# Row maxima with a zero fourth part, placed by one transfer, and transposed between the products of two key blocks

## The edit

The parts get a fourth one that GpSimd fills with zeros once. With it the rows of `mx_parts`, in their order (half, part, head), lie in `stack` at one constant distance, so one DMA of 16 rows takes the place of two of 6 rows; the zero row goes to rows that were zero. The waits count one transfer for each group in place of two. In turn 2 of a stage the transposes of the group after stand between the value products of key block 1 and those of blocks 2 and 3, on TensorE and in the order that the other engines follow.

```diff
+    for k in range(2):
+        place("maxT", k, k - 1, 2)
     for k in range(K):
         if k < K - 2:
             place("weigh", (k, 0), k + 1, 0)
-            for kb in (1, 2, 3):
+            place("weigh", (k, 1), k + 1, 2)
+            place("maxT", k + 2, k + 1, 2)
+            for kb in (2, 3):
                 place("weigh", (k, kb), k + 1, 2)
-        place("maxT", k, k - 1, 2)
...
-        mx_parts = sb("mx_parts", [P, 2, 2, 3, GP, QT], BF16)
+        mx_parts = sb("mx_parts", [P, 2, 2, 4, GP, QT], BF16)
...
-        mx_rows = sb("mx_rows", [G * 3, 2, S], BF16)
+        mx_rows = sb("mx_rows", [G * 4, 2, S], BF16)
...
-            return m[0:G * 3, 0:S // 2].bitcast(BF16)
+            return m[0:G * 4, 0:S // 2].bitcast(BF16)
...
-                for half in range(2):
-                    first = half * HALF + MAX_ROW
-                    sp.dma_start(stack[first:first + 2 * STEP + 1:STEP, b, g * GP:(g + 1) * GP, 0, :],
-                                 mx_rows[half * 3 * GP:(half + 1) * 3 * GP, k % 2, :]).then_inc(max_placed[k % 2], 16)
+                sp.dma_start(stack[MAX_ROW:P:2 * STEP, b, g * GP:(g + 1) * GP, 0, :], mx_rows[:, k % 2, :])\
+                    .then_inc(max_placed[k % 2], 16)
...
+            nc.gpsimd.memset(mx_parts[:, :, :, 3], 0.0)
...
-                        act.wait_ge(max_placed[arg % 2], 16 * 2 * (arg // 2))
+                        act.wait_ge(max_placed[arg % 2], 16 * (arg // 2))
...
-                    pe.wait_ge(max_placed[k % 2], 16 * 2 * (k // 2 + 1))
+                    pe.wait_ge(max_placed[k % 2], 16 * (k // 2 + 1))
```

## The computation

```python
xn = _layernorm(x, axis=-1)
# attention
scores = jnp.einsum('bhqd,bhkd->bhqk', q, k) / jnp.sqrt(jnp.float32(hd))
scores = jnp.where(causal, scores, neg)
attn = jax.nn.softmax(scores, axis=-1)
new_attn = resid_gain * attn + skip_gain * eye[None, None] - centre_gain * uniform[None, None]
out = jnp.einsum('bhqk,bhkd->bhqd', new_attn, v)
...
# experts
dispatch = jnp.einsum('tec,td->ecd', sec_mask, tokens)
h = jax.nn.relu(jnp.einsum('ecd,edh->ech', dispatch, w1))
expert_out = jnp.einsum('ech,ehd->ecd', h, w2)
ans = jnp.einsum('tec,ecd->td', combine_weights, expert_out)
...
x = x + s * _silu(ans)
```

## The kernel as it stood

| what | value |
|---|---|
| time, median of 3 runs | 236.9 us (235.84 to 238.21) |
| profiled execution, its own time | 237.5 us |
| profiled execution, span | 235.6 us |
| mean granted TensorE clock | 0.959 |
| busy: TensorE (PE) | 205.5 us, 87% |
| busy: VectorE (DVE) | 182.5 us, 77% |
| busy: ScalarE (ACT) | 137.3 us, 58% |
| busy: GpSimd (POOL) | 104.6 us, 44% |
| chain that ended last, by engine | PE 58%, DVE 18%, POOL 8%, issue 7%, DMA 4% |
| copies of the transposed maxima, `mx_rows` (L761) | x16, 585 ns each |
| idle of ScalarE ahead of those copies | 14.9 us |

### One profiled run, no edit

The page is one execution under the profiler, slowest core; times in us unless marked ns, Lnnn a source line. Parts: engine busy times, 40 slices in busy tenths (PEclk is TensorE's granted clock), DMA queues, the critical chain, the costliest instruction groups (busy, mean ns, idle before and its releaser), DMA issues.

```text
span 235.6 us, 4892 instructions
## 1 busy us (share of the span) xinstructions
PE 205.5 (87%) x1736; PEld 117.4 (50%) x1738; DVE 182.5 (77%) x560; ACT 137.3 (58%) x269; POOL 104.6 (44%) x142
## 2 busy tenths in 40 slices
PE   5977488589599998999999989999999998887981
PEld 1455222123366655465656555656565653444561
DVE  5893969896546796789888967898888798984474
ACT  4464213563276766764767667647676764567850
POOL 8009477587571616631253134312531326777023
PEclk9999979967859999999999999999999999999998
DMA  5979301811912122495143234951420002212015
GB/s 165 291 176 258 111 33 56 198 52 32 268 39 70 32 84 91 120 235 139 19 127 95 83 91 115 221 160 19 129 86 0 5 2 59 57 48 58 13 31 147
DMA packets 28905, 23.65 MB, mean 100 GB/s; under 512 B 2657, under 2 KB 25778, under 8 KB 28850
## 3 DMA queue, kind: packets, MB, share of 16 engines
q1 hardware_dynamic: 27824, 21.26, 34.9%
q0 software_dynamic: 1024, 2.07, 3.2%
q10 hardware_dynamic: 34, 0.01, 0.0%
HBM read 13.40 MB, written 4.72 MB: 77 GB/s over the span
## 4 chain that ended last, share of the span: by engine, by line
PE 58%; DVE 18%; POOL 8%; issue 7%; DMA 4%; ACT 2%; SPq 1%; POOLq 0%; DVEq 0%; ACTq 0%
PE o_bank L954 13%; PE s_bank L910 9%; PE mi_bank L1000 8%; PE s_bank L810 5%; PE mi_bank L1010 5%; POOL slot_rows L585 5%; DVE s_bank L1153 5%; PE s_bank L882 3%; PE mi_bank L990 3%; PE mi_bank L795 2%; PE s_bank L782 2%; DMA slot_sb<-slot_rows 2%; DMA stack<-mx_rows 2%; DVE attn L1297 1%; PE mi_bank L973 1%
## 5 line engine op out<-in xcount | busy, mean ns | idle before, releaser
L730 ACT ACTIVATE probs<-s_bank 128x512 f32<-128x512 f32 x160 | 86.5, 594 | 37.0 <-PE s_bank L910 30.1
L1153 DVE CUSTOM_DVE_ANT_0 s_bank<-s_bank,causal 128x512 f32<-128x512 f32 (+1 forms) x128 | 77.8, 644 | 21.2 <-PE s_bank L810 21.0
L626 POOL TENSOR_SCALAR_AFFINE_SELECT probs<-probs 128x512 f32<-128x512 f32 x52 | 32.4, 636 | 85.2 <-ACT probs L730 85.2
L810 PE MATMUL s_bank<-stack 64*128 64x512 bf16 (+3 forms) x256 | 56.3, 313 | 5.5 <-DVE mx L1153 4.3
L910 PE MATMUL s_bank<-stack 64*128 64x128 bf16 (+3 forms) x256 | 49.5, 310 | 4.5 <-DMA stack<-mx_rows 3.1
L954 PE MATMUL o_bank<-probs,v_row 128*18 128x256 f32 (+3 forms) x512 | 41.4, 442 | 0.0
L1157 DVE TENSOR_REDUCE mx<-s_bank 128x2 f32<-128x256 f32 (+1 forms) x64 | 32.7, 553 | 1.8 <-PE s_bank L882 1.8
L910 PEld LDWEIGHTS s_bank<-stack 64*128 64x128 bf16 x256 | 15.3, 95 | 31.7 <-ACT probs L730 16.6
L810 PEld LDWEIGHTS s_bank<-stack 64*128 64x128 bf16 x256 | 19.3, 95 | 18.1 <-DVE mx L1153 12.5
L1000 PE MATMUL mi_bank<-slot_xT,w_sb 128*128 128x160 f32 x128 | 22.0, 314 | 2.2 <-DVE rest L1133 2.2
L954 PEld LDWEIGHTS o_bank<-probs,v_row 128*18 128x18 f32 x512 | 11.9, 97 | 19.4 <-issue 13.6
(11 more groups left out here) (140 smaller groups left out, 259.1 us busy)
## 6 DMA issues: line engine op xcount, KB each, us to landing
w_sb<-in_L_ffn_w SPq DMA_DIRECT2D x32, 256.0 KB, 3.2
stack<-parts SPq DMA_DIRECT2D x24, 256.0 KB, 4.4
slot_sb<-slot_rows SPq DMA_DIRECT2D x5, 256.0 KB, 5.4
result_rows<-slot_sb SPq DMA_DIRECT2D x5, 256.0 KB, 2.3
x_sb<-in_L_attn_x SPq DMA_DIRECT2D x4, 256.0 KB, 4.5
out<-w_sb SPq DMA_DIRECT2D x3, 256.0 KB, 2.3
stack<-mx_rows SPq DMA_DIRECT2D x32, 6.0 KB
slot_rows<-in_L_attn_x SPq DMA_DIRECT2D x1, 256.0 KB, 6.2
```

What stands on the lines that cost most here:

```text
L626: nc.gpsimd.affine_select(out=v, in_=v, compare_op=ALU.is_ge, fill=0.0, base=0, pattern=[[0, G], [1, P]], channel_multiplier=-1).then_inc( ...
L730: nc.scalar.activation(probs[:, k % 2, S2_ITEMS[at], :], scores_bank(n)[:, :], ACT.Exp, scale=SCALE).then_inc(s2_free, 1)
L810: mm = nc.tensor.matmul(pt[:, j * w:(j + 1) * w] if len(blocks) > 1 else pt[:, 0:w], stack[rows, b, g * GP + j, 0, qt * P:(qt + 1) * P], s ...
L1153: nc.vector.tensor_tensor_reduce(bank, bank, causal[:, S - w:S], 1.0, NEG, ALU.add, ALU.max, mx[:, k % 2, half, j, qt:qt + 1]).then_inc(s1 ...
```

## Measured

Slower: a run takes 0.59% more time than it did.

| kernel | time, median | ratio to the kernel before, 95% interval |
|---|---|---|
| before | 237.57 us (20 runs) | 1 |
| after | 238.21 us (20 runs) | 1.0059 (1.0033 to 1.0086) |

The changed kernel is slower by 0.6%: 0.0059 x 237.6 us = 1.4 us (0.8 to 2.0 us). The ratio leaves out executions more than 1.5% above the fastest of the same kernel, so it is not the quotient of the two medians, which differ by 0.64 us. The profiled execution of the changed kernel took 237.23 us with a span of 235.2 us, against 237.5 and 235.6 us before. It is one of its quicker ones, with a mean granted clock of 0.969 where the mean over its twenty executions was 0.955. So the two spans don't show the loss; stages have to be compared with stages.

The account below looks back on a forecast made before the run. It took TensorE to bound the kernel where the change acts. Terms of -1.9, +1.4 and +0.7 us summed to +0.2 us; with a chance of closer exponentials it took -0.4 us: 236.5 us, range 233.8 to 239.0 us.

Parts of the forecast that it names:

- the right wait in the right four stages: Transposes before key blocks 2 and 3: TensorE would stand 0.7 us for the split in four of fourteen stages.
- two of the four are the last ones, where the stand is hidden in the wait for the transfer: Last two stages: the wait for the split costs nothing; only the other two late stages cost, 1.4 us in all.
- the sum of "+0.2 us": Whole kernel: -1.9 us for the single transfer, +1.4 us for waits on the split, +0.7 us for broken runs of products.
- a chance that earlier copies on ScalarE let the later exponentials run closer: ScalarE after the earlier transposes: exponentials may run closer; with this chance the forecast went from +0.2 to -0.4 us.
- 1.6 us ... plus at most 0.3 us for the others: Placing transfers: one lands 0.8 us earlier, gaining 1.6 us for the last two groups, at most 0.3 us at other waits.
- The part put at 0.3 us: TensorE's waits for placing transfers other than those of the last two groups: a gain of at most 0.3 us.
- Breaking a run of products in two may cost 0.05 us in each of 14 stages.: TensorE's value products, split by the transposes after key block 1: an estimated cost of 0.7 us in all.
- The strong case against: Split late in all stages: TensorE stands 0.7 us in ten more, time about 240 us; slower by over 1% given 0.18.

## Afterwards

### Why the prediction was wrong

The prediction was 236.5 us, that is 0.4 us less than before and "likeliest no change". The measured kernel is 1.4 us slower (0.8 to 2.0 us). It had the right wait in the right four stages. What it had wrong is what hides that wait, and the last step from its sum to its forecast.

**The main cause.** TensorE waits before the transposes in four stages, because VectorE's split of the maxima ends after the products of key block 1 are done. The four new waits are 0.66, 0.66, 0.61 and 0.62 us, 2.6 us in all. With the transposes put back in just these four stages, the kernel took 2.7 us less than the whole change (about 1.6 to 3.8 us, worked out from the two intervals; ratio to the kernel before 0.9944 in place of 1.0059). With only the new order, and two transfers as before, it was 1.8 us slower than before (0.9 to 2.7 us, ratio 1.0076). With work of GpSimd moved so that the waits became 2.5 us longer, the changed kernel lost another 2.4 us (about 0.8 to 4.0 us).

**The step that failed: "two of the four are the last ones, where the stand is hidden in the wait for the transfer. That costs 2 x 0.7 = 1.4 us."** TensorE waited for the placing transfer in both late stages, 1.17 and 0.80 us. The prediction took that wait as removed, for a gain of 1.6 us, and hid the new wait in it as well; but a wait can only be spent once. The kernel before at the end of the last stage (L910 are the second scores, L954 the value products):

```profile
216.09 0.40 PE L910 MATMUL s_bank<-stack 64*128 64x512 bf16 x2 [0.80 <-DMA stack<-mx_rows]
...
217.07 1.38 PE L954 MATMUL o_bank<-probs,v_row 128*18 128x512 f32 x12
```

The kernel after in both stages (the same as L912 and L956, the transposes as L986):

```profile
202.80 0.33 PE L986 MATMUL mi_bank<-identb,mx_parts 128*16 128x128 bf16 x3 [0.61 <-DVE mx_parts L1273]
...
206.23 0.37 PE L912 MATMUL s_bank<-stack 64*128 64x512 bf16 x1 [0.29 <-ACT probs L732]
...
207.00 1.05 PE L956 MATMUL o_bank<-probs,v_row 128*18 128x512 f32 x8
...
211.51 0.33 PE L986 MATMUL mi_bank<-identb,mx_parts 128*16 128x128 bf16 x3 [0.62 <-DVE mx_parts L1273]
```

The waits for the transfer are gone and the waits for the split are there. The products of key block 0 mark a stage: from 207.38 to 217.07 us the last one took 9.69 us in the kernel before, and from 207.00 to 216.59 us it took 9.59 us in the kernel after. The kernel with the four transposes put back needed 8.80 us. The stage ahead of it took 10.56 us before, 10.49 us after and 10.10 us with the four put back. So the two last stages together gained 0.17 us, where the prediction counted 1.6 us. Against the kernel with the four transposes put back, the four late stages cost 0.53 + 0.32 + 0.39 + 0.79 = 2.0 us, and not 1.4 us in two of them.

**The last step, from the sum of "+0.2 us" to "-0.4 us".** The prediction's own sum had the right sign. It took 0.6 us off for a chance that earlier copies on ScalarE let the later exponentials run closer, with no row that priced it, and after it had said that these copies "free nothing that TensorE waits for". The runs show a gain of that size by another way, and it doesn't add to the rest. ScalarE's idle time before the copies fell from 14.9 to 9.3 us, and the stage at 81 us became 0.13 us shorter with the new order. With the new order and two transfers, TensorE's wait for the transfers in the last two stages fell from 2.0 to 0.7 us, and the two stages took 19.9 us in place of 20.25 us in spite of two new waits. That gain, too, comes out of the wait that the single transfer removes.

**The gain of the single transfer, "1.6 us ... plus at most 0.3 us for the others".** The total was about right: with the single transfer alone the kernel was 2.0 us faster (ratio 0.9916, 1.0 to 3.0 us). The last two stages gave 0.46 and 0.89 us, 1.35 in place of 1.6 us, in the kernel with the four transposes put back. The part put at 0.3 us was larger. It is the start of the kernel: the second scores wait there for the transfer (0.65 us at 42.6 us and 0.47 us at 51.1 us in the kernel before), and behind them come ScalarE's exponentials, GpSimd's masks, its scatter, and the load of the expert slots. From the first transposes of the maxima to that load it took 20.4 us in each of three kernels with two transfers, and 19.6 to 19.9 us in five with one. The products of the second group began at 68.9 to 69.7 us in the five and at 70.3 to 71.3 us in the three, but part of that is TensorE's clock. The kernel with the single transfer alone began that load at 58.73 us and the kernel before at 58.78 us. The products still lay 1.15 us apart (69.16 and 70.31 us), with a granted clock of 0.73 and 0.53 on average between 64 and 70 us. Whether the clock differs there because of the change isn't shown. In one stage the single transfer lost: see the last section.

**"Breaking a run of products in two may cost 0.05 us in each of 14 stages."** It costs nothing that can be seen. Stages with the split in time took 10.01, 10.63 and 13.48 us after, and 10.00, 10.63 and 13.48 us before. This error of 0.7 us leaned the right way and covered part of the others: without it the sum would have been -0.5 us, so its right sign was luck.

**What was right.** The split is in time in ten of fourteen stages and late in four, with a wait of 0.6 to 0.7 us. The strong case against, a wait in all stages and 240 us, did not happen.

**Put together.** -2.0 us for the single transfer and +1.8 us for the order, each alone, would give -0.2 us; together they gave +1.4 us. The traces show where they don't add. In the last two stages the single transfer gained 1.35 us (with the transposes put back), the order alone 0.37 us, and both together only 0.17 us. That is 1.55 us less than the sum of the two, as both draw on the same waits for the transfer. The intervals of the single ratios are 1 us wide to each side, so the agreement with 1.6 us is partly chance. Not all of the loss is placed: from the stage at 95 us to the products at 217 us the trace of the changed kernel is 0.95 us longer than that of the kernel before, and it had gained 0.7 us in the head and 0.13 us at 81 us. So, without what TensorE's clock made of the head, this one pair of traces shows about 0.1 us of loss in all, where the ratio gives 1.4 us. The difference stays open.

**Why the split is late in the middle stages.** GpSimd works on the low parts of the next batch at that time. The kernel before, timeline:

```profile
96.73 2.28 POOL L443 TENSOR_TENSOR parts<-rest,parts 128x512 bf16<-128x512 f32 x2 [1.27 <-ACT parts L688]
...
97.05 1.29 DVE L1157 TENSOR_REDUCE mx<-s_bank 128x2 f32<-128x512 f32 x2
...
98.38 0.65 DVE L1265 CAST mx_parts<-mx 128x16 bf16<-128x16 f32 x1
...
98.95 0.64 POOL L626 TENSOR_SCALAR_AFFINE_SELECT probs<-probs 128x512 f32<-128x512 f32 x1
...
99.07 0.55 DVE L1267 TENSOR_TENSOR mx_rest<-mx,mx_parts 128x16 f32<-128x16 f32 x1
```

The cast of 16 columns takes 0.65 us in place of 0.17 and ends at 99.03, where GpSimd's subtractions end (99.01). The next operation takes 0.55 us in place of 0.17 and ends at 99.62, where GpSimd's mask ends (99.59). The reduction at 97.05, which reads PSUM, runs beside GpSimd at 0.65 us each; the mean of all of this size is 0.69 us. With GpSimd's subtractions held back until the split was done, TensorE no longer waited before the transposes in the two middle stages, and these took 1.5 us less than in the whole change (a part of it because a transfer was no longer waited for either). The Trainium skill, page "SBUF — State Buffer", section "SBUF: two separate sides", says that VectorE and GpSimd share a pair of ports and that this pair is "an exclusive lock, not a bandwidth split": the one that comes second is blocked for the whole instruction. It says so for VectorE operations in a 2-port mode, or with two SBUF inputs against a GpSimd operation that reads SBUF. The ends that meet within 0.03 us agree; that the cast, with one input, runs in a 2-port mode is shown by no run here. In the last two stages the split is late because it starts late: its first cast began 0.26 and 0.36 us after the products of block 1, where it starts 0.30 us or more before them in all other stages. Why it starts late there was not tested.

### What to carry to other kernels

When work is moved earlier on the engine that bounds the kernel, look for the end of its producer in every stage, and count each late one unless a row shows what hides it: here the split had 0.34 us or more to spare in nine of fourteen stages, and TensorE waited 0.6 to 0.7 us for it in four others. A wait that one half of a change removes can't also hide a cost that the other half adds; write the two as one sum for each stage. A correction at the end of a sum needs a row and a price like any other term. A change that bundles a gain and a loss is worth taking apart: the single transfer alone was 2.0 us faster, the order alone 1.8 us slower.

### What the runs showed of the hardware

- A VectorE operation on 16 columns went from 0.17 us to 1.09 us while GpSimd ran a 512-column subtraction of two SBUF operands, and the second of two such in a row ended at 100.20 us, where GpSimd's pair ended at 100.18. The kernel before became 1.3 us faster (0.5 to 2.2 us) when GpSimd's subtractions, and the placing of their result, were moved behind the split, though nothing there waits for the split.
- The single transfer did not land earlier everywhere. At 142 us of the kernel before, with parts, weights and results in the same queue, the two transfers had landed 12.6 us after the stage began. The single one landed 13.2 us after it in the kernel with it alone, and TensorE waited for it 0.52 us. Its chain of waits in that stretch:

```profile
148.23 6.01 DMA stack<-mx_rows
```

The transfer was issued 1.3 us ahead of the two of the kernel before (149.52 us) and landed 0.6 us ahead of them, but all the rest of that kernel was 1.2 us ahead by then. It has 16 rows in place of 6, which may mean that it waits for more DMA engines to drain. The Trainium skill, page "DMA: Bandwidth & Descriptors", section "Why a DMA increments its semaphore by 16 and not by 1", says that a DMA runs on up to 16 engines that finish independently, and that all must be done. No run here varied the number of rows, so this stays open. The number of rows alone doesn't make it late: where the last two transfers of the low parts were put behind the placing transfer, a single one of 16 rows had landed 12.6 us after the stage began, and TensorE did not wait for it.
- The granted clock varies between executions of one kernel: in the changed kernel 0.942 went with spans of 238.2 to 238.5 us, and 0.969 with 235.1 and 235.2 us. In three profiled executions of other kernels it was 0.91 on average between 195 and 215 us, and 0.66 between 200 and 205 us, so for a part of that stretch at 1.2 GHz. With the single transfer alone, TensorE had been busy for 121.0 of the 125 us before it, at full clock, and 24 products there took 2.77 us in place of 1.49. The kernel before was busy for 121.4 us of the same 125 us and kept the full clock. A single pair of spans can hide a loss of 1.4 us, and did so here.
